# Row products and DMA transposes in the second attention of a two-layer decoder

**Profiler page.** The page is one execution under the profiler, slowest core; times in us unless marked ns, Lnnn a source line. Parts: engine busy times, 40 slices in busy tenths (PEclk is TensorE's granted clock), DMA queues, the critical chain, the costliest instruction groups (busy, mean ns, idle before and its releaser), DMA issues. The chain is left out here.

```text
span 1057.3 us, 24743 instructions; the slowest of 8 cores (1051.8 to 1057.3 us)
## 1 busy us (share of the span) xinstructions
PE 956.1 (90%) x9594; PEld 644.3 (61%) x9659; DVE 719.7 (68%) x1515; ACT 617.3 (58%) x1396; POOL 348.8 (33%) x590
## 2 busy tenths in 40 slices
PE   5999985999999867999869999999999987999996
PEld 2454444766676523444347777777678756588884
DVE  5435435799889666767337898888888885566562
ACT  4234373677778637778646566666656633337663
POOL 2433433333244136668711112322232134332000
PEclk9999996899999988999989999999999996999999
DMA  8500900000000043424330000100000003505550
GB/s 263 182 2 9 309 1 1 2 2 2 2 2 2 2 115 97 65 56 80 67 100 2 2 2 2 42 2 2 2 2 3 2 1 88 163 17 179 181 176 24
DMA packets 48411, 59.59 MB, mean 56 GB/s; under 512 B 37083, under 2 KB 37339, under 8 KB 45480
## 3 DMA queue, kind: packets, MB, share of 16 engines
q1 hardware_dynamic: 47768, 57.99, 19.3%
q10 hardware_dynamic: 432, 0.01, 0.0%
q0 software_dynamic: 96, 0.01, 0.0%
HBM read 48.54 MB, written 1.05 MB: 47 GB/s over the span
## 5 line engine op out<-in xcount | busy, mean ns | idle before, releaser
L739 ACT ACTIVATE x_probs<-x_banks,x_ntop 128x77 f32<-128x77 f32 x256 | 79.0, 335 | 32.2 <-DVE x_ntop L621 32.2
L1357 PE MATMUL f_banks<-store_store,f_qhT 128*128 128x512 bf16 x250 | 57.4, 379 | 6.4 <-DMA f_qhT<-f_qh 4.6
L2539 DVE TENSOR_TENSOR store_store<-store_store 128x1024 bf16<-128x1024 f32 x30 | 37.2, 1241 | 27.9 <-ACT store_store L2617 27.8
L739 ACT ACTIVATION_READ_ACCUMULATOR x_probs<-x_banks,x_ntop 128x1 f32 x256 | 55.4, 216 | 0.0
L2121 PE MATMUL a_banks<-a_xh,store_wh 128*128 128x128 bf16 x512 | 50.7, 223 | 3.2 <-ACT a_v L1946 1.8
L412 PE MATMUL a_banks<-a_wh,a_xh 128*128 128x512 bf16 x186 | 50.0, 389 | 3.7 <-DVE a_wl L273 1.7
L1314 PE MATMUL f_banks<-store_first,f_qxT 128*128 128x512 bf16 x126 | 40.0, 399 | 14.7 <-ACT f_qxT L1243 10.6
L2869 PE MATMUL l_banks<-all_x,store_store 128*128 128x256 bf16 x384 | 48.4, 277 | 4.2 <-DVE all_x L2595 3.2
L412 PE MATMUL a_banks<-a_wh,a_xl 128*128 128x512 bf16 x191 | 50.8, 390 | 0.0
L2121 PE MATMUL a_banks<-a_xl,store_wh 128*128 128x128 bf16 x512 | 50.5, 222 | 0.0
L2121 PE MATMUL a_banks<-a_xh,store_wl 128*128 128x128 bf16 x512 | 50.3, 222 | 0.0
(11 more groups left out here) (441 smaller groups left out, 2808.8 us busy)
## 6 DMA issues: line engine op xcount, KB each, us to landing
store_store<-in_w_f SPq DMA_DIRECT2D x32, 512.0 KB, 4.4
store_store<-in_w_f SPq DMA_DIRECT2D x8, 1024.0 KB, 14.7
all_x<-in_x SPq DMA_DIRECT2D x16, 256.0 KB, 2.7
store_store<-in_w_x SPq DMA_DIRECT2D x4, 1024.0 KB, 9.5
store_store<-in_w_a SPq DMA_DIRECT2D x4, 512.0 KB, 9.8
store_store<-in_w_a SPq DMA_DIRECT2D x4, 256.0 KB, 6.2
store_store<-in_w_x0q SPq DMA_DIRECT2D x1, 1024.0 KB, 11.2
store_store<-in_w_x0k SPq DMA_DIRECT2D x1, 1024.0 KB, 14.0
```

The source lines that it names most:

```text
L739: e = nc.scalar.activation(probs[:, p, h], psS(j)[:, n], ACT.Exp, bias=ntop[:, p, h:h + 1], accum_out=total[:, p, h:h + 1])
L1357: mm = nc.tensor.matmul(psY, qhT[:, p, c, :], ffn.down(c), start=c == 0, stop=c == FC - 1)
L2539: nc.vector.tensor_tensor(wl[:, r].rearrange("p w c t -> p (w c t)"), raw[:, r], wh[:, r].rearrange("p w c t -> p (w c t)"), ALU.subtract) ...
```

**Starting point.**

| | before |
|---|---|
| median of 3 runs, us | 1059.04 (1058.84 to 1059.33) |
| the profiled execution's time, us | 1059.42 |
| its span, us (slowest core) | 1057.3 |
| spans of the 8 cores, us | 1051.8 to 1057.3 |
| TensorE matmul, busy | 956.1 us, 90% |
| TensorE weight load, busy | 644.3 us, 61% |
| VectorE, busy | 719.7 us, 68% |
| ScalarE, busy | 617.3 us, 58% |
| GpSimd, busy | 348.8 us, 33% |

**Reference program.**

```python
# layer 0: attention, cross attention (16 heads over 77 context rows), quantised feed-forward
# layer 1, the part that changes: "infini" attention in segments of 64 tokens
def step(carry, qkv):                       # per segment, per head, dk = 32
    M, z = carry
    q, k, v = qkv                           # q = xn @ W_q.T, k = xn @ W_k.T, v = xn @ W_v.T
    sq = _sigma(q)                          # elu + 1
    A_mem = (sq @ M) / (sum(sq * z) + EPS)
    scores = where(causal, -inf, q @ k.T / sqrt(dk))
    A_dot = softmax(scores) @ v
    A_s = beta * A_mem + (1 - beta) * A_dot # the mixed result "a"
    sk = _sigma(k)
    V_prev = (sk @ M) / (sum(sk * z) + EPS)
    return (M + sk.T @ (v - V_prev), z + sum(sk)), A_s
# x = x + A @ W_o.T ; then the next layernorm of x ("new x") and its similarity to the context
```

**Modification.**

- Second attention: queries and keys are computed in rows, 12 matmuls of 512 columns each, into one PSUM bank; ScalarE copies the rows to SBUF, and four TensorE transposes turn them.
- Second attention: tiles 2 to 15 of the normalised tile, 0 to 14 of the mixed result and 0 to 12 of the new x are split in rows in SBUF, the high part on ScalarE and the low part on GpSimd; one DMA transpose, issued by SyncE, turns both parts. The other tiles go as before.
- Cross attention: tiles 2 to 15 of the normalised tile are split in rows (the low part stays on VectorE) and turned by a DMA transpose; the addition of the moved product to x goes from VectorE to GpSimd.
- Buffers of the normalised tile, the mixed result and the scores go from two to one, and the lists of steps get another order.

```diff
 # cross attention
+        def _(sp):
+            for t in range(BY_PE, TB):
+                reached(sp, xl_ready, t)
+                freed(sp, qT_psum, t)
+                sp.dma_start_transpose(xT[:, t % 2], split[:].rearrange("p h n -> p (h n)")).then_inc(x_turned[t % 2], 16)
...
+                reached(pool, moved_ready, t)
+                nc.gpsimd.tensor_tensor(x[:, t], x[:, t], moved[:, t % 2], ALU.add).then_inc(x_moved, 1)
...
-                reached(dve, moved_ready, t)
-                nc.vector.tensor_tensor(x[:, t], x[:, t], moved[:, p], ALU.add).then_inc(x_moved, 1)
...
             def low_xn(t, p):
...
+                    nc.vector.tensor_tensor(split[:, 1], xn[:], split[:, 0], ALU.subtract).then_inc(xl_ready, 1)
...
             def turn_xn(t, p):
 
+                if t >= BY_PE:
+                    return
 # second attention
+        XN_BY_PE = 2
+        A_BY_DMA = TB - 1
+        NEW_BY_DMA = TB - 3
...
+            def turn_a(t, p):
+
+                if t < A_BY_DMA:
+                    reached(sp, al_ready, t)
+                    freed(sp, y_psum, t)
+                    sp.dma_start_transpose(aT[:, p], a_split[:].rearrange(flat)).then_inc(a_turned[p], 16)
...
+            run_stages(sp, [(5, turn_a), (1, turn_xn), (6, turn_new), (5, load_w1)])
...
+            def split_low(low_ready, high_ready, source, split, t):
+
+                reached(pool, high_ready, t)
+                if t:
+                    reached(pool, low_ready, t - 1)
+                nc.gpsimd.tensor_tensor(split[:, 1], source, split[:, 0], ALU.subtract).then_inc(low_ready, 1)
...
-            run_stages(pool, [(6, choose), (6, new_scale), (7, first_own(own_scale)), (0, layernorm_scale), (4, once(low_context)),
+            run_stages(pool, [(6, new_scale), (5, low_a), (6, choose), (7, first_own(own_scale)), (1, low_xn),
+                              (0, layernorm_scale), (6, low_new), (4, once(low_context)),
                               (6, each(low_w2))], until=TB + 4)
...
+                    reached(act, xn_ready, t)
+                    xn_by_dma(act, t - 1)
+                    nc.scalar.copy(xn_split[:, 0], xn[:]).then_inc(xh_ready, 1)
...
+            def keep_q_row(t, p):
+
+                reached(act, q_raw, t)
+                freed(act, q_psum, t, back=1)
+                nc.scalar.copy(q_row, psRaw).then_inc(q_raw_kept, 1)
...
-            def turned_projection(bank, weight, t, p):
-                for j in range(DC):
-                    for n, (w, s) in enumerate([(wh, xh), (wh, xl), (wl, xh)]):
-                        for c in range(DC):
-                            mm = nc.tensor.matmul(bank[:, j * P:(j + 1) * P], w[:, weight, c, j * P:(j + 1) * P],
-                                                  s[:, p, c, :], start=n + c == 0, stop=n == 2 and c == DC - 1)
+            def row_projection(bank, weight, t, p):
+
+                for n, (s, w) in enumerate([(xh, wh), (xl, wh), (xh, wl)]):
+                    for c in range(DC):
+                        mm = nc.tensor.matmul(bank, s[:, p, c, :], w[:, weight, c, :], start=n + c == 0,
+                                              stop=n == 2 and c == DC - 1)
                 return mm
...
             def queries(t, p):
 
                 reached(pe, xl_ready, t)
+                xn_by_dma(pe, t)
+                freed(pe, k_raw_kept, t, back=1)
+                row_projection(psRaw, WQ, t, p).then_inc(q_raw, 1)
+
+            def turn_queries(t, p):
+
+                reached(pe, q_raw_kept, t)
                 freed(pe, v_ready, t, back=1)
-                turned_projection(psA, WQ, t, p).then_inc(q_psum, 1)
+                for c in range(DC):
+                    mm = nc.tensor.transpose(psA[:, c * P:(c + 1) * P], q_row[:, c * P:(c + 1) * P], ident[:])
+                mm.then_inc(q_psum, 1)
...
-            run_stages(pe, [(5, once(common_row)), (3, turn_sk), (3, read_memory(0)), (5, turn_a), (2, queries),
-                            (4, finish(context_w1)), (4, turn_probs), (3, sum_update(0)),
-                            (1, turn_xn), (2, keys), (7, similarity), (4, attend), (3, read_memory(1)), (2, values),
-                            (6, turn_new), (5, out_projection), (3, sum_update(1)), (3, local_scores)], until=TB + 4)
+            run_stages(pe, [(3, turn_sk), (3, read_memory(0)), (5, once(common_row)), (2, queries),
+                            (4, finish(context_w1)), (7, similarity), (2, turn_queries), (4, turn_probs),
+                            (3, sum_update(0)), (1, turn_xn), (2, keys), (4, attend), (3, read_memory(1)),
+                            (2, turn_keys), (2, values), (6, turn_new), (5, out_projection), (3, sum_update(1)),
+                            (3, local_scores)], until=TB + 4)
```

More of the change, by code:

```diff
@@ L521, in l0_cross_attention, with turned @@
          integers_ready) = (ph.sem(n) for n in names)
+        x_turned = [ph.sem(f"x_turned{p}") for p in range(2)]
         block = ctx.enter_context(nc.Block())
+        BY_PE = 2
+        def turned(eng, t):
+            if t >= BY_PE:
+                eng.wait_ge(x_turned[t % 2], (t - BY_PE) // 2 * 16 + 16)
         def early(stage):
@@ L744, in high_xn @@
             def high_xn(t, p):
-                reached(act, xnT_psum, t)
-                freed(act, qT_psum, t)
-                nc.scalar.copy(xh[:, p].rearrange(flat), psT).then_inc(xh_ready, 1)
+                if t < BY_PE:
+                    reached(act, xnT_psum, t)
+                    nc.scalar.copy(xh[:, p].rearrange(flat), psT).then_inc(xh_ready, 1)
+                else:
+                    reached(act, xn_ready, t)
+                    turned(act, t - 1)
+                    nc.scalar.copy(split[:, 0], xn[:]).then_inc(xh_ready, 1)
             def keep_pT(chunks):
@@ L783, in turn_xn @@
                 for c in range(DC):
-                    mm = nc.tensor.transpose(psT[:, c * P:(c + 1) * P], xn[:, p, c * P:(c + 1) * P], ident[:])
+                    mm = nc.tensor.transpose(psT[:, c * P:(c + 1) * P], xn[:, c * P:(c + 1) * P], ident[:])
                 mm.then_inc(xnT_psum, 1)
@@ L1437, in l1_attention @@
         WQ, WK, WV, WO = range(4)
-        score = inf.room(0).rearrange("p (b n k) -> p b n k", b=2, n=H)
+        score = inf.room(0)[:, 0:2 * D].rearrange("p (n k) -> p n k", n=H)
+        q_row, k_row = (inf.room(0)[:, n * D:(n + 1) * D] for n in (2, 3))
         expo, relu = (inf.room(1)[:, n * 2 * D:(n + 1) * 2 * D].rearrange("p (w c s t) -> p w c s t", w=2, c=DC, s=2)
@@ L1443, in l1_attention @@
         sk = inf.room(2)[:, 2 * D:4 * D].rearrange("p (b n) -> p b n", b=2)
[L1444 to L1448, removed]
+        xn = ph.sb("xn", [P, D])
+        xn_split = ph.sb("xn_split", [P, 2, D], BF16)
+        xT = ph.sb("xT", [P, 2, 2 * DC, P], BF16)
+        xh, xl = xT[:, :, 0:DC], xT[:, :, DC:2 * DC]
+        a_split = ph.sb("a_split", [P, 2, D], BF16)
+        aT = ph.sb("aT", [P, 2, 2 * DC, P], BF16)
+        ah, al = aT[:, :, 0:DC], aT[:, :, DC:2 * DC]
         stats = ph.sb("stats", [P, 2, 6])
@@ L1458, in l1_attention @@
         own_mv, own_rs = (small[:, a:b].rearrange("p (b n) -> p b n", b=2) for a, b in ((12, 16), (16, 24)))
-        new_h, new_l = (inf.store[:, u * F + 2 * D + P:u * F + 3 * D + P].bitcast(BF16)
-                        .rearrange("p (b c t) -> p b c t", b=2, c=DC) for u in (3, 5))
+        new_split, newT = (inf.store[:, u * F + 2 * D + P:u * F + 3 * D + P].bitcast(BF16) for u in (5, 3))
+        newT, last_newT = (w.rearrange("p (c t) -> p c t", t=P) for w in (newT, new_split))
+        new_split = new_split.rearrange("p (h n) -> p h n", h=2)
         mask = ph.sb("mask", [P, SEG], BF16)
@@ L1502, in l1_attention, with xn_by_dma, a_by_dma, new_by_dma @@
          sim_top) = (ph.sem(n) for n in names)
+        q_raw, q_raw_kept, k_raw, k_raw_kept = (ph.sem(n) for n in ("q_raw", "q_raw_kept", "k_raw", "k_raw_kept"))
+        xn_turned, a_turned, new_turned = ([ph.sem(f"{n}_turned{p}") for p in range(2)] for n in ("xn", "a", "new"))
         block = ctx.enter_context(nc.Block())
+        XN_BY_PE = 2
+        A_BY_DMA = TB - 1
+        NEW_BY_DMA = TB - 3
+        def xn_by_dma(eng, t):
+            if t >= XN_BY_PE:
+                eng.wait_ge(xn_turned[t % 2], (t - XN_BY_PE) // 2 * 16 + 16)
+        def a_by_dma(eng, t):
+            t = min(t, A_BY_DMA - 1)
+            if t >= 0:
+                eng.wait_ge(a_turned[t % 2], t // 2 * 16 + 16)
+        def new_by_dma(eng, t):
+            t = min(t, NEW_BY_DMA - 1)
+            if t >= 0:
+                eng.wait_ge(new_turned[t % 2], t // 2 * 16 + 16)
+        def new_parts(t):
+            w = last_newT if t == NEW_BY_DMA + 1 else newT
+            return w[:, 0:DC], w[:, DC:2 * DC]
         rows = [slice(0, SEG), slice(SEG, P)]
@@ L1544, in _, with turn_xn, turn_new, load_w1 @@
             sp.dma_start(late.raw_inner, d["w_f1a"]).then_inc(late.inner_in, 16)
-            sp.wait_ge(late.w2_low, DC)
```

(115 more changed lines are left out.)

75 lines of the change are left out of this document (44 added, 31 removed).

**Outcome.** The kernel now needs 3.5% more time.

| | before | after |
|---|---|---|
| undisturbed runs, us | 1058.84 to 1061.36 (4 runs) | 1096.10 and 1097.14 |
| ratio of these | | 1.0351, 95% interval 1.0329 to 1.0374 |
| span of the profiled run, us | 1057.3 | 1094.3 |
| TensorE matmul, busy | 956.1 us, 90% | 962.1 us, 88% |
| VectorE, busy | 719.7 us | 709.5 us |

The kernel got 3.5% slower. Runs in which one die ran at a lower clock than the other are left out here and in the experiments; for the changed kernel these are two runs of 1171 and 1187 us.

The account below looks back on a forecast made before the run. TensorE was taken to set the pace; 3.8 us less in the second attention and 5.3 in the cross attention sum to 9.1, other effects cancelling, so 1059 - 9 gives 1050 us, 8 times in 10 between 1038 and 1068.

Parts of the forecast that it names:

- mostly off this path: Both attentions: the work that the change adds lies mostly outside TensorE's path, which was taken to set the pace.
- has room: ScalarE, busy 65 to 77 of 100 us, can take two more copies of 0.58 us a tile.
- stays under its limit: GpSimd, busy about 30 of 100 us, can take over VectorE's three subtractions a tile and the cross attention's addition.
- the longer way of queries and keys through row, copy and transpose: Its cost, with a slower fill and drain, was taken to cancel against VectorE's relief in the cross attention; net zero.
- The price of the transposes that go: Second attention: 42 sets of four fp32 transposes leave TensorE, each holding its load queue for 0.38 us.
- 32 new sets: Second attention: transposes gained for rows of queries and keys; set against 42 lost, 10 x 0.38 = 3.8 us less.
- The cross attention was mis-sized: Cross attention: TensorE loses 14 sets of transposes, forecast to save 5.3 us.
- The way to a slower kernel that I named: Late transpose DMAs, 1 us of wait in each of 30 iterations, about 1080 us; expected at most in part; slower 0.28.
- no row has such a transfer: DMA transposes of 256 KB: no profile row to price them; the nearest, a 256 KB load, lands after 2.7 us.
- GpSimd's passes hold up VectorE: Each GpSimd pass may hold up a VectorE operation, as with the cross attention's addition, which took 2.01 us.
- I had put these as equal: Query and key products: 48 matmuls of 128 columns stream as many columns as 12 of 512, saving next to nothing.

**Why the prediction was wrong.**

The main cause of the slowdown is a place in GpSimd's list: the step in which GpSimd takes the core's own share of x (the selection) stands behind a step that waits long. With nothing changed but the selection put back to the head of that list, the kernel took 1069.4 us instead of 1096 to 1097, so 27 of the 37 us hang on it.

- I forecast 1050 us from 1059; measured were 1096 to 1097, beyond the range that ended at 1068. The direction was wrong.
- The step that failed was that what comes on is "mostly off this path", because ScalarE "has room" and GpSimd "stays under its limit". Both have room: 59 to 66 and 38 to 45 of 100 us busy. But room is an average, and each engine takes its steps in order. The diff moved the scale of the new x ahead of the selection. In the iteration read, that scale waits 10.84 us for VectorE, and the selection (3.3 us) starts only after it. ScalarE's normalisation in place waits for the selection (37.0 us in nine waits), and TensorE waits for what ScalarE does next: 19.0 us for the key rows, 8.4 us for the reading of the keys. With only the copy of the key rows moved ahead of the normalisation the kernel still took 1094.15 us, and TensorE waited 25.6 us at the output projection instead: all of ScalarE's queue is held, not one copy. The order of the lists was in the diff; I priced the work and didn't read the order.
- That the longer way of queries and keys through row, copy and transpose (the detour), with a slower fill and drain, would cancel against a relief of VectorE also failed. With the selection in its place, the loop over the tiles (from the first to the last subtraction that feeds the memory update) took 307.1 us with the detour and 285.0 us without it. TensorE waited 6.2 us for the query rows and 12.1 us at the output projection, because ScalarE reads the keys later. To these 18.3 us come the transposes back, 32 sets of 0.38 us, 12.2 us; the products in rows save 32 times 0.26 us, 8.3 us; and without the detour TensorE waits 7.4 instead of 1.1 us for VectorE. That accounts for 15.9 of the 22.1 us. By the windows of the two loops, TensorE was busy for 280 against 270 us and idle for 26 against 15 us. In the kernel as changed the loop also starts 2.6 us later than with the cross attention alone changed, which is the fill, and the stretch behind it takes 16.7 us more than before.
- With the selection behind the scale, undoing the detour gave only 3 us, since the loop was then set by a chain in which no product of queries or keys stands: output projection, residual addition, statistics on VectorE, scale and selection on GpSimd, normalisation and reading of the keys on ScalarE, next output projection, 21.57 us in the iteration read.
- The price of the transposes that go, 42 sets of 0.38 us or 16.0 us, isn't refuted. With the detour undone and the selection in its place, where no sets come back, the loop took 17.2 us less than before. That the two numbers lie close doesn't show the price: TensorE's busy time in the loop fell by 21 us and its idle time rose by 4. Netting this price against 32 new sets was right as work and left out the waits around them.
- The cross attention was mis-sized: I gave it 5.3 us for TensorE's transposes, and changed alone it made the kernel 11.0 us faster (1049.87 against 1060.86). Which part VectorE's lost addition has in that wasn't isolated. The 2.01 us that I quoted for this addition, where GpSimd was at work beside it, was its longest; its median was 0.69 us.
- The way to a slower kernel that I named, DMA transposes that arrive late, was not the one that came. The transposes land after 3.1 us, and in the loop TensorE doesn't wait for them. In the drain, the last tiles with which the pipeline runs empty, it does, and again because of the list. With the selection alone put back, TensorE waited there 3.5 and 2.1 us for the transposed mixed result. With its low part put ahead of the scale as well, these waits fell to 0.9 us together and the ratio to before from 1.0076 to 1.0015. And "no row has such a transfer" was an oversight: the trace of the kernel before has DMA transposes in the feed-forward stage, which landed after 4.3 us there.
- That GpSimd's passes hold up VectorE came as said. In the second attention VectorE's step `sigma_q`, which combines two SBUF tiles, took 569 ns on average instead of 422, and the addition to the mixed result 892 instead of 716; that is some 7 us of VectorE's time in all, and what it cost the kernel wasn't separated. The Trainium skill, "SBUF — State Buffer", section "SBUF: two separate sides", states that VectorE and GpSimd share a port pair under an exclusive lock, and that a VectorE operation with two SBUF inputs contends for it with a GpSimd operation that reads SBUF. The trace agrees: both of these operations have two SBUF inputs, and the multiplication just before the addition, with one input in PSUM, kept its 691 ns. VectorE's busy time over the whole kernel still fell, from 719.7 to 709.5 us.

What stays open: of the 37 us, 16.7 lie behind the loop. With both GpSimd steps put ahead of the scale the stretch from the last memory update to the end still took 205.3 us (857.0 to 1062.3) against 198.8 before, and with the selection first and the detour undone 209.0 us. The waits in the last three tiles, the order of TensorE's steps there and the granted clock (0.56 to 0.58 before and 0.59 with both steps ahead, between 880 and 900 us) weren't separated. The step from two buffers to one wasn't run by itself either. With the selection first and the detour undone it is still in the kernel, and the loop is faster than before, so any cost of it there is less than what the rest gains.

**What to carry to other kernels.**

Where engines run fixed lists, a moved step is priced by its place: ask for each step what it waits for, and what stands behind it in the same queue. A step that waits long (here 10.84 us for statistics) belongs behind the steps whose input is ready by then. A buffer changed in place ties the engine that overwrites it to the slowest reader of the old value, so the reader's place in its list matters more than its 3.3 us of work. And undo two suspects together as well as one by one: putting the selection first gave 27 us and undoing the detour 3 us, both together 53 (29, 5.5 and 54 by the ratios to the runs of the kernel before beside them).

**What the runs showed of the hardware that I had not expected.**

- A DMA transpose of 128 partitions by 1024 bf16 values from SBUF to SBUF landed after 3.1 us at the median, in both attentions alike, and in the second attention three an iteration were issued by SyncE without TensorE waiting for them in the loop.
- The query product took 2.48 us as 12 matmuls of 512 columns (685.84 to 688.32 us, from its first weight load to the next step's, in the kernel as changed) and 2.74 us as 48 of 128 columns (701.62 to 704.36 with turned products put back). I had put these as equal; the form with 36 more weight loads took 0.26 us longer, with a granted clock of 1.00 in both windows.
- A wait of 3.36 us, with TensorE idle, was followed by a stretch at the lower clock level (0.66 on average over 4 us). The output projection and the start of the residual addition behind it took 4.17 us instead of the 2.79 us of one iteration earlier.
